# Stacked score operands at every third partition, sent in fewer transfers, in another order

**Profile.** One profiled execution on the slowest core, in us unless ns is written; L12 is line 12 of the kernel. 1 busy time (PEld: TensorE's weight loads), 2 busy tenths in 40 slices (PEclk: granted clock), 3 DMA queues, 4 the chain that ended last, 5 costly groups with the idle time before them and its releaser, 6 DMA issues.

```text
span 173.9 us, 2070 instructions; the slowest of 8 cores (170.5 to 173.9 us)
## 1 busy us (share of the span) xinstructions
PE 151.1 (87%) x736; PEld 99.7 (57%) x736; DVE 117.7 (68%) x214; ACT 78.7 (45%) x121; POOL 87.9 (51%) x64
## 2 busy tenths in 40 slices
PE   0585998999999699906999999999999989999990
PEld 0453686788888478705785444253443225888890
DVE  0535988996095078802689765695689896699852
ACT  2122558455982111200227886475667981311340
POOL 1020679930999910110495599788877660000080
PEclk9999789999999999995799999999999999999999
DMA  4999999514314999982605100000000001000014
GB/s 123 151 325 297 320 324 348 179 26 102 65 42 110 235 207 272 221 181 41 209 0 185 64 0 2 0 4 0 4 0 6 0 0 64 9 4 0 0 65 176
DMA packets 8592, 18.95 MB, mean 109 GB/s; under 512 B 1586, under 2 KB 2498, under 8 KB 7938
## 3 DMA queue, kind: packets, MB, share of 16 engines
q1 hardware_dynamic: 7490, 15.37, 31.9%
q0 software_dynamic: 1088, 3.41, 7.4%
HBM read 11.24 MB, written 1.05 MB: 71 GB/s over the span
## 4 chain that ended last, share of the span: by engine, by line
PE 55%; DMA 9%; issue 8%; POOL 8%; DVE 7%; SPq 6%; ACT 5%; POOLq 0%
PE ps L395 10%; PE ps L544 9%; DMA w_raw<-in_w 7%; PE ps L424 6%; PE ps L414 5%; PE ps L512 5%; PE ps L378 4%; PE ps L380 4%; PE ps L379 4%; PE ps L432 4%; SPq L280 4%; DVE m_run L957 3%; POOL wq_lo L822 3%; DMA ks<-kst_lo 3%; POOL sums L839 3%
## 5 line engine op out<-in xcount | busy, mean ns | idle before, releaser
L957 DVE TENSOR_REDUCE m_run<-ps 128x1 f32<-128x512 f32 x64 | 44.0, 691 | 27.4 <-PE ps L395 26.7
L839 POOL TENSOR_TENSOR sums<-prob 128x2048 f32<-128x2048 f32 x7 | 32.1, 4582 | 10.4 <-ACT prob L683 10.4
L683 ACT ACTIVATE prob<-ps 128x1024 f32<-128x1024 f32 x32 | 31.2, 1023 | 12.9 <-PE ps L414 12.7
L395 PE MATMUL ps<-ks,qs 97*128 97x512 f32 x64 | 27.6, 435 | 8.0 <-issue 5.6
L395 PEld LDWEIGHTS ps<-ks,qs 97*128 97x128 f32 x64 | 12.3, 194 | 22.2 <-DVE m_run L957 10.8
L414 PE MATMUL ps<-qs,ks 99*128 99x512 f32 x64 | 20.2, 410 | 0.0
L424 PE MATMUL ps<-prob,vals 128*32 128x512 f32 x128 | 17.0, 604 | 0.0
L822 POOL TENSOR_TENSOR wf_lo<-wf_raw,wf_hi 128x512 fp32r<-128x512 f32 x4 | 5.1, 1285 | 22.6 <-ACT wf_hi L655 22.6
L883 POOL TENSOR_TENSOR y_out<-y_out,x 128x512 f32<-128x512 f32 x3 | 3.9, 1295 | 23.9 <-ACT y_out L798 23.9
L414 PEld LDWEIGHTS ps<-qs,ks 99*128 99x128 f32 x64 | 11.3, 189 | 6.6 <-ACT prob L683 3.2
L456 PE MATMUL ps<-w_hi 128*128 128x512 f32 x16 | 5.7, 490 | 9.1 <-ACT w_hi L655 9.1
(11 more groups left out here) (137 smaller groups left out, 343.1 us busy)
## 6 DMA issues: line engine op xcount, KB each, us to landing
w_raw<-in_w SPq DMA_DIRECT2D x8, 256.0 KB, 8.2
qs<-qst_hi POOLq DMA_DIRECT2D x8, 192.0 KB, 6.7
ks<-kst_hi SPq DMA_DIRECT2D x8, 192.0 KB, 8.2
x_sb<-in_x SPq DMA_DIRECT2D x1, 1024.0 KB, 10.5
wq_raw<-in_wq SPq DMA_DIRECT2D x1, 1024.0 KB, 11.6
wk_raw<-in_wk SPq DMA_DIRECT2D x1, 1024.0 KB
wv_raw<-in_wv SPq DMA_DIRECT2D x1, 1024.0 KB
w_raw<-in_w SPq DMA_DIRECT2D x1, 1024.0 KB, 23.3
```

The costliest lines, as they stand in the source:

```text
L395: M.matmul(ps[:, 4 + turn % 2, :], qs[0:MASK_ROW + 1, h, qt * P:(qt + 1) * P], ks[0:MASK_ROW + 1, h, :], start=True, stop=True).then_inc(n ...
L683: A.activation(prob[:, u % 4, 2 * half:2 * half + 2, :], ps[:, 2 * half:2 * half + 2, :], ACT.Exp, scale=SCALE).then_inc(exp_done, 1)
L839: G.tensor_tensor(sums[:, pair % 2, :, :], prob[:, u % 4, :, :], prob[:, u % 4 + 1, :, :], ALU.add).then_inc(sum_done, 1)
L957: V.tensor_reduce(dst, ps[:, 4 + turn % 2, :], AX, ALU.max).then_inc(nat_done, 1)
```

**Timings so far.**

| what | value |
|---|---|
| time, median of 3 runs | 177.11 us (176.09 to 179.17) |
| time of the profiled execution | 175.65 us |
| its span, slowest core (core 2) | 173.9 us; the 8 cores 170.5 to 173.9 us |
| TensorE matmul busy | 151.1 us (87%), 736 instructions |
| VectorE busy | 117.7 us (68%) |
| GpSimd busy | 87.9 us (51%) |
| ScalarE busy | 78.7 us (45%) |
| chain that ended last | TensorE 55%, DMA 9%, SyncE's queue 6% |

**Computes.**

```python
q = _split_heads(Q @ W_q.T + b_q)        # Q: layernorm of x, (4, 1024, 512), 16 heads of 32
k = _split_heads(K @ W_k.T + b_k)        # K, V: ctx_1024, (4, 2048, 512)
v = _split_heads(V @ W_v.T + b_v)
scores = jnp.einsum('bhqd,bhkd->bhqk', q, k) * scale
scores = jnp.where(mask == 0, -jnp.inf, scores)
attn = jax.nn.softmax(scores, axis=-1)
out = jnp.einsum('bhqk,bhkd->bhqd', attn, v)
x = x + out.transpose(0, 2, 1, 3).reshape(bsz, t, h * dk) @ W_o.T + b_o
h = layernorm(x) @ weight @ aux_weight1 @ aux_weight2
x = x + jnp.tanh(h + bias)
```

**Patch.** The columns of the q and k weights and biases are permuted on their way in, so that partition 4r + g of a head group's tile holds element r of head g. The three stacked blocks lie interleaved, at every third partition of `qs` and `ks` instead of in three runs of 32. One transfer then builds one block of a whole head group: 3 transfers for each stack of groups 0 and 1 instead of 12 for group 0. Groups 2 and 3 go together in 12 transfers for q and 12 for k. All are issued by SyncE, in the order q0, q1, k0, k1, q of 2 and 3, k of 2 and 3; GpSimd issues none. The first L395 matmul comes after 12 passes instead of 27. ScalarE's high parts of wv and w3 are made partly earlier, between the q and context copies; the k parts come ahead of the w1·w2 parts; and VectorE's three small `n_b` operations go behind the q parts, the last as a tensor_scalar.

```diff
-        ALONE = 27
+        ALONE = 12
...
-        STACKED = (slice(0, 1), slice(1, HG))
-
-        def stack(eng, dst, parts, sources, done, groups_):
+        def stack(eng, dst, parts, sources, m, done):
+
+            for block_, part in enumerate(parts):
+                eng.dma_start(dst[block_:TERMS:3, 4 * m:4 * m + 4, :].bitcast(F32),
+                              sources[part][:, m, :].bitcast(F32)).then_inc(done, 16)
+
+        PAIR = slice(2, HG)
+        STACKS = (3, 3, 12)
+
+        def stack_pair(eng, dst, parts, sources, done):
 
             for block_, part in enumerate(parts):
                 for g in range(4):
-                    eng.dma_start(dst[block_ * DK:(block_ + 1) * DK, :, :].bitcast(F32).rearrange("r (m g) n -> r m g n", g=4)[:, groups_, g, :],
-                                  sources[part][g * DK:(g + 1) * DK, groups_, :].bitcast(F32)).then_inc(done, 16)
+                    eng.dma_start(dst[block_:TERMS:3, :, :].bitcast(F32).rearrange("r (m g) n -> r m g n", g=4)[:, PAIR, g, :],
+                                  sources[part][g:P:4, PAIR, :].bitcast(F32)).then_inc(done, 16)
...
-            sp.wait_ge(q_l, 1)
-            stack(sp, qs, Q_PARTS, (qst_hi, qst_lo), q_stacked[0], STACKED[0])
+            for m in range(2):
+                stack_q(m)
             sp.wait_ge(ctxT_ps, GT)
             sp.dma_start(qs[MASK_ROW:MASK_ROW + 1, :, :].bitcast(F32).rearrange("p h (a n) -> p (h a) n", n=P),
                          ones[0:1, :].bitcast(F32).unsqueeze(1).to_broadcast([1, H * QT, P])).then_inc(qs_rows, 16)
-            for part in range(2):
-                stack_k(0, part)
-            for part in range(2):
-                sp.wait_ge(k_stacked[part], 16 * 12)
+            for m in range(2):
+                stack_k(0, m)
+            sp.wait_ge(q_l, HG)
+            stack_pair(sp, qs, Q_PARTS, (qst_hi, qst_lo), q_stacked[2])
+            sp.wait_ge(k_l, HG)
+            stack_pair(sp, ks, K_PARTS, (kst_hi, kst_lo), k_stacked[2])
+            for m, count in enumerate(STACKS):
+                sp.wait_ge(k_stacked[m], 16 * count)
...
-                if what == "nat" and n < 2 and p == 0:
-                    pe.wait_ge(q_stacked[n], 16 * 12)
-                    pe.wait_ge(k_stacked[n], 16 * 12)
+                if what == "nat" and n < 3 and p == 0:
+                    pe.wait_ge(q_stacked[n], 16 * STACKS[n])
+                    pe.wait_ge(k_stacked[n], 16 * STACKS[n])
...
             high_q(0)
+            act.wait_ge(wv_in, 16)
+            for kc in range(2):
+                high(wv_hi[:, kc, :], wv_raw[:, kc, :], wv_h)
...
             for m in range(HG):
+                high_k(0, m)
                 high_p12(m)
-                high_k(0, m)
...
-            pool.wait_ge(q_l, HG)
-            pool.wait_ge(ctxT_ps, GT)
-            stack(G, qs, Q_PARTS, (qst_hi, qst_lo), q_stacked[1], STACKED[1])
...
-            link(V.tensor_scalar(n_b[:, 1:2], n_b[:, 0:1], 1.0, None, ALU.min))
-            link(V.reciprocal(n_b[:, 2:3], n_b[:, 1:2]))
-            link(V.tensor_tensor(n_b[:, 3:4], n_b[:, 1:2], n_b[:, 2:3], ALU.mult))
             dve.wait_ge(bqkv_in, 16)
             low_q(0)
...
             low_q(3)
+            link(V.tensor_scalar(n_b[:, 1:2], n_b[:, 0:1], 1.0, None, ALU.min))
+            link(V.reciprocal(n_b[:, 2:3], n_b[:, 1:2]))
+            link(V.tensor_scalar(n_b[:, 3:4], n_b[:, 1:2], n_b[:, 2:3], None, ALU.mult))
...
+    def by_row(a):
+
+        return a.reshape(*a.shape[:-1], HG, 4, DK).swapaxes(-1, -2).reshape(a.shape)
...
-        "wq": chunks(get["L0_xattn_W_q"].T), "wk": chunks(get["L0_xattn_W_k"].T), "wv": chunks(get["L0_xattn_W_v"].T),
+        "wq": chunks(by_row(get["L0_xattn_W_q"].T)), "wk": chunks(by_row(get["L0_xattn_W_k"].T)), "wv": chunks(get["L0_xattn_W_v"].T),
```

More of the change, by code:

```diff
@@ L170, in build @@
         ks_rows, qs_rows, ones_set, mask_rows = sems("ks_rows qs_rows ones_set mask_rows")
-        q_stacked, k_stacked = sems("q_stacked0 q_stacked1"), sems("k_stacked0 k_stacked1")
+        q_stacked, k_stacked = sems("q_stacked0 q_stacked1 q_stacked2"), sems("k_stacked0 k_stacked1 k_stacked2")
         nat_ps, nat_done, mT_h, m_rows = sems("nat_ps nat_done mT_h m_rows")
@@ L272, in build, with stack_q, stack_k @@
         block = es.enter_context(nc.Block())
-        STACKED = (slice(0, 1), slice(1, HG))
-        def stack(eng, dst, parts, sources, done, groups_):
+        def stack(eng, dst, parts, sources, m, done):
[5 more added lines that the diff above has]
+        def stack_pair(eng, dst, parts, sources, done):
             for block_, part in enumerate(parts):
                 for g in range(4):
-                    eng.dma_start(dst[block_ * DK:(block_ + 1) * DK, :, :].bitcast(F32).rearrange("r (m g) n -> r m g n", g=4)[:, groups_, g, :],
-                                  sources[part][g * DK:(g + 1) * DK, groups_, :].bitcast(F32)).then_inc(done, 16)
+                    eng.dma_start(dst[block_:TERMS:3, :, :].bitcast(F32).rearrange("r (m g) n -> r m g n", g=4)[:, PAIR, g, :],
+                                  sources[part][g:P:4, PAIR, :].bitcast(F32)).then_inc(done, 16)
         @block.sync
         def _(sp):
-            def stack_k(k, part):
-                sp.wait_ge(k_l, k * HG + STACKED[part].stop)
-                stack(sp, ks, K_PARTS, (a_hi, a_lo) if k else (kst_hi, kst_lo), k_stacked[part], STACKED[part])
+            def stack_q(m):
+                sp.wait_ge(q_l, m + 1)
+                stack(sp, qs, Q_PARTS, (qst_hi, qst_lo), m, q_stacked[m])
+            def stack_k(k, m):
+                sp.wait_ge(k_l, k * HG + m + 1)
+                stack(sp, ks, K_PARTS, (a_hi, a_lo) if k else (kst_hi, kst_lo), m, k_stacked[min(m, 2)])
             def mask_in_rows(k):
@@ L348, in groups @@
                     mask_in_rows(k)
-                    for part in range(2):
-                        stack_k(k, part)
+                    for m in range(HG):
+                        stack_k(k, m)
                     for hg in range(HG):
@@ L608, in groups @@
                     pe.wait_ge(v_done, (k + 1) * GT)
-                    for part in range(2):
-                        pe.wait_ge(k_stacked[part], 16 * 12 * (k + 1))
+                    for m, count in enumerate(STACKS):
+                        pe.wait_ge(k_stacked[m], 16 * (count + 3 * k * (1 if m < 2 else 2)))
                     pe.wait_ge(mask_rows, 16 * GT * (k + 1))
@@ L728, in _ @@
             high_ctx(1)
+            for kc in range(2, KC):
+                high(wv_hi[:, kc, :], wv_raw[:, kc, :], wv_h)
             high_q(2)
@@ L731, in _ @@
             high_ctx(3)
+            act.wait_ge(w3_in, 16)
+            for kc in range(2):
+                high(w3_hi[:, kc, :], w3_raw[:, kc, :], w3_h)
             high_q(3)
[L733 to L737, removed]
+            for kc in range(2, KC):
                 high(w3_hi[:, kc, :], w3_raw[:, kc, :], w3_h)
             for m in range(HG):
+                high_k(0, m)
                 high_p12(m)
-                high_k(0, m)
             for j in range(GT):
@@ L1066, in _ @@
             low_q(3)
+            link(V.tensor_scalar(n_b[:, 1:2], n_b[:, 0:1], 1.0, None, ALU.min))
+            link(V.reciprocal(n_b[:, 2:3], n_b[:, 1:2]))
+            link(V.tensor_scalar(n_b[:, 3:4], n_b[:, 1:2], n_b[:, 2:3], None, ALU.mult))
             for m in range(HG):
+                low_k(0, m)
                 low_p12(m)
-                low_k(0, m)
             for what, n, p in ORDER:
@@ L1185, in chunks @@
         return _np.ascontiguousarray(w.reshape(KC, P, D).transpose(1, 0, 2))
+    def by_row(a):
+        return a.reshape(*a.shape[:-1], HG, 4, DK).swapaxes(-1, -2).reshape(a.shape)
     get = {n: _np.asarray(a) for n, a in inputs.items()}
-    bias = [get["L0_xattn_b_q"].reshape(KC, P).T, get["L0_xattn_b_k"].reshape(KC, P).T, get["L0_xattn_b_v"].reshape(KC, P).T]
+    bias = [by_row(get["L0_xattn_b_q"]).reshape(KC, P).T, by_row(get["L0_xattn_b_k"]).reshape(KC, P).T, get["L0_xattn_b_v"].reshape(KC, P).T]
     shared = {
-        "wq": chunks(get["L0_xattn_W_q"].T), "wk": chunks(get["L0_xattn_W_k"].T), "wv": chunks(get["L0_xattn_W_v"].T),
+        "wq": chunks(by_row(get["L0_xattn_W_q"].T)), "wk": chunks(by_row(get["L0_xattn_W_k"].T)), "wv": chunks(get["L0_xattn_W_v"].T),
         "wo": chunks(get["L0_xattn_W_o"].T), "w1": chunks(get["L0_ffn_weight"].T), "w2": chunks(get["L0_ffn_aux_weight1"]),
```

**Estimate beforehand.** TensorE was taken as the bound, starved by the stacks. Removing both stops and the slow clock, 2.0 + 5.6 + 2.5 = 10.1 us, takes 177.1 to 167.0 us, range 164.5 to 170.5.

**After the run.** Run time went down by 5.2%.

The changed kernel takes 168.02 us (median; 167.57 to 171.61) against 177.73 us for the kernel before in the same comparison: a ratio of 0.9475 with a 95% interval of 0.9374 to 0.9576, so 9.7 us less. In some executions of the kernel before, of the layout alone and of the old transfers, and in none of the other kernels here, pairs of cores ran at a lower granted clock to the end (0.86 to 0.89 in the mean of a core); there only the spans of the other cores are compared.

A forecast was written before the change was run, and what follows sets the result against it.

The forecast's parts named there:

- The main cause: TensorE, starved by the q and k stacks, loses 10.1 us to standing still and a lowered clock.
- The first stop: TensorE waits 2.03 us for the first group's k stack; 3 issues replacing 12 should let it land by 54 us.
- The second stop: TensorE waits 5.61 us before the second head group's first score, because that group shares 4.7 MB of transfers with groups 2 and 3.
- The clock: After the 5.61 us wait TensorE's granted clock was 0.52 for 5.3 us, losing another 2.5 us that should return.
- Steps that were true and worth nothing: k0 no longer behind the w1·w2 parts; the 6.83 us `n_b` operation no longer holds up q's low parts.
- The rival: Strided transfers on one queue move at half rate, pairs land near 83 us, time about 181 us; chance of slower 0.03.

The follow-up runs named there:

- the layout alone: Kernel before with only interleaved rows and permuted columns, 3 transfers for group 0's stacks; four cores at clock 0.98 took 168.5 to 170.0 us.
- the old transfers: Changed kernel with runs of 32 partitions and 12 transfers a stack again, in the new order; 174.57 us in the fastest execution, up to 184.98.

**Why the prediction was right: two stops and a slow clock went, and little came back.**

The forecast was 167.0 us from 177.1; the measurement is 168.02 from 177.73. Point by point:

- **The main cause.** TensorE no longer stands still for stacked operands. On the slowest core before, it stood 2.0 us ahead of the first stacked score and 5.6 us ahead of the second head group's, and the granted clock after that was 0.52, near the lower level of 1.2 GHz, for 5.3 us (2.5 us lost). The forecast added these to 10.1 us. Measured from the first value pass to the last weight pass, the stretch fell from 39.5 to 29.1 us, 10.4 us, with no stop and a clock of 1.00 throughout.

- **How much of the number is luck.** The sum was taken from one core, the one that stood longest: over the eight cores before, the first stop took 1.9 to 4.2 us, the second 1.2 to 5.6, and both together 4.3 to 7.6. On six of the eight the clock also fell to about 0.5 behind the first stop, which the forecast did not price. The median core's span fell by 8.25 us and the two profiled executions differ by 8.1 us (175.65 and 167.57); the 9.7 us between the medians lie nearer the forecast because the other executions of the kernel before took 176.1 to 179.2 us.

- **The first stop: fewer issues.** The forecast held that 12 issues of about 0.62 us, not the bytes, kept k's first stack. With the 12 transfers of 64 KB and runs of 32 partitions put back into the changed kernel, SyncE issued without pause while the DMA engines ran at 104 GB/s and 0.45 of their time; the stop ahead of the first score returned on all eight cores (2.4 to 5.6 us) and the median core took 170.75 us instead of 164.75; part of that is a further stop of 0.8 to 3.8 us for the maxima rows, sent behind the longer issuing. With only the new layout put into the kernel before, that stop was gone on all eight cores. Both directions agree. Where nothing held it up, an issue took 0.59 to 0.65 us whether the transfer held 64, 128 or 256 KB, so the size set the rate: 64 KB in 0.63 us is 104 GB/s. For loads from HBM, measured with transfers issued by GpSimd, the Trainium skill (DMA: Bandwidth & Descriptors, section "Bandwidth") says to batch transfers and calls those under 64 KB dominated by descriptors. This case's transfers between parts of SBUF agree in direction only: 64 KB transfers, one after another, moved 104 GB/s, and the 128 KB ones of the changed kernel 226 GB/s (from 61 to 66 us, when only they were sent). The count of transfers and the stride of the rows were not changed apart from each other, but the stride shows no price or gain of its own: with the DMA engines full, transfers of 192 KB moved 234 GB/s in runs of 32 partitions (the kernel before) and 229 GB/s at every third partition (the changed kernel with group 1 put back into the transfers of groups 2 and 3).

- **The second stop: when the rest is sent, more than what shares a transfer.** The forecast blamed group 1's sharing its transfers with groups 2 and 3. That step was too strong. With the sharing put back into the changed kernel, the stop was only 0.6 to 1.6 us, the clock stayed at 1.00 and the time was 168.24 us, the same. What ends this stop is the landing of the last of k's rest (its stacks of groups 1 to 3): on all eight cores of the three kernels that have the stop, SyncE's next transfer, which waits for k's stacks alone, goes out 0.02 to 0.03 us before TensorE starts again. From its first issue to its last landing the rest of q and k took 24.5 us before (core 2, from 55.1 us), 21.7 us with the layout alone (core 0, from 53.5 us) and 23.6 us with the sharing put back (core 0, from 49.2 us), so much of when the stop ends is set by when the rest is first sent. Before, q's rest waited on GpSimd's queue behind its weight parts until 55 us, and then met k's rest in full DMA engines; SyncE now sends it, from 49 us on where the sharing was put back and 53 us in the changed kernel. With the layout alone and that queue kept, the second stop was 4.5 to 5.0 us on all eight cores, and one q transfer took 12.2 us to land. The number of passes ahead and the engines' order are ruled out as causes below. The move from GpSimd to SyncE by itself was not run, so this half of the cause rests on the two runs together. In the changed kernel group 1's own, smaller stacks go ahead of the rest as well, and there is no stop at all.

- **The clock.** The slow clock was rightly put in the sum as a consequence of the long stop: around the end of a stop of 4.7 us (layout alone, 72 to 76 us) it was 0.56 and in the next 6 us 0.73, and behind one of 1.6 us (the sharing put back) it stayed at 1.00.

- **What the forecast did not have.** In the profiled execution TensorE waited 2.6 us on the slowest core for gathered context rows, and the passes began at 55.2 us instead of 52.6; k0 was issued at 48.8 us and not at 46. Of 10.4 us, that leaves the 7.8 us by which the passes ended earlier. In another execution of the same kernel six of eight cores waited under 0.7 us, and on a core without the wait k0 was issued at 45.3 us. So the wait is for the most part a spread of the loads; that the change adds something to it is not excluded.

- **Steps that were true and worth nothing.** The `n_b` product of two 128x1 tiles fell from 6.83 to 0.21 us, and k's parts were made ahead of the w1·w2 parts. With the engines' order of before put back the product took 6.97 us again, and TensorE still did not wait for the stacks; the kernel took 165.1 to 170.8 us, 168.55 in the median: q's first stack is not what the score waits for last. The Trainium skill (SBUF — State Buffer, section "Who interferes with whom") says that a VectorE operation with two SBUF inputs contends with a GpSimd operation that reads SBUF. The trace agrees: before, the product ran from 29.5 to 36.3 us and ended as GpSimd's run of subtractions ended, at 36.3 us. On core 3 of the layout alone GpSimd paused from 29.51 to 29.77 us, and the product begun at 29.15 us took 0.39 us. With 27 passes ahead of the first score instead of 12 the time was 166.72 us, no slower: with the stacks in time, TensorE has the same work either way.

- **The rival.** Half the transfer rate for the strided rows on one queue would have cost the whole gain (181 us). The pairs' transfers moved 226 GB/s, and k's last had landed before 71.2 us, when the next transfer waiting for them was issued; the forecast had said about 70.

**What to carry to other kernels.**

When a transfer is late, read the DMA share of the stretch in which it is issued: at 0.45 with the issuing engine busy all the time, fewer and larger transfers help, and a layout that lets one transfer carry a whole block is worth a permutation of the weights on their way in. At 1.05 fewer issues alone left a stop of 4.5 to 5.0 us here, and sending earlier brought it down to 0.6 to 1.6 us. Count a stop of TensorE with the slower clock that may follow it, and take the sum over all cores and not from the slowest alone.

**What was not expected of the hardware.**

A stop of 5.6 or 4.7 us was followed by a granted clock of 0.52 to 0.73 for 5 us and more, and stops of 0.6 to 1.6 us, with group 1's transfers shared with groups 2 and 3 again, by none: they did not show in the time beyond its spread (168.24 against 168.02 us). Near 2 us it went either way. Before, 2.03 us on core 2 left the clock at 1.00, and 1.93 us on core 0 brought it to 0.50 (below: the stop, then a stretch with length, busy time, granted clock, DMA share, GB/s):

```profile
60.17 0.47 PE L395 MATMUL ps<-ks,qs 97*128 97x512 f32 x1 [1.93 <-DMA ks<-kst_lo]
62.00:64.00 2.00, 2.00 (x6) 0.50 1.01 202
```

So a stop of about 2 us can bring the slow clock too; none of 1.6 us or less at the stacks did so in these runs.
